# Four conditional residual layers: choosing layer 2's code piece once per tile

## The edit

The choice among the four pieces moves from inside a half to the level of the tile, as a tree: one adapter or two, then the slots. Each piece holds both halves. The matmuls and their order, the waits and the signals stay, and so does the number of matmuls in the code.

```diff
-            def layer2_half(t, variant, n, adapter_next):
-                for v in range(4):
-                    with pe.If(variant % 4 == v):
-                        for k in range(K):
-                            if n == 0 and adapter_next and k in (ROW_BLOCK, CAST_BLOCK):
...
-                            for i, (xp, wp) in enumerate(PASSES):
...
+            def layer2_pure(t, variant, slot, adapter_next):
+                for n in range(HALVES):
+                    cols = slice(n * BANK, n * BANK + BANK)
+                    for k in range(K):
+                        maxima_between(t, variant, n, k, adapter_next)
+                        for i, (xp, wp) in enumerate(PASSES):
+                            last = nc.tensor.matmul(psZ[:, cols], xT[1][:, xp, k, :], weights2(slot, wp, k, n),
+                                                    start=k == 0 and i == 0, stop=k == K - 1 and i == 2)
+                last.then_inc(l2_done, 1)
+            def layer2_mixed(t, variant, first_slot, adapter_next):
...
+                            for h, slot in enumerate((first_slot, 1 - first_slot)):
+                                rows = slice(h * C, h * C + C)
+                                last = nc.tensor.matmul(psZ[rows, cols], xT[1][:, xp, k, rows], weights2(slot, wp, k, n),
...
+            def maxima_between(t, variant, n, k, adapter_next):
+                if n == 0 and adapter_next and k in (ROW_BLOCK, CAST_BLOCK):
+                    with pe.If(variant > 3):
...
+                    with pe.If(variant < 4):
+                        pe.sem_inc(trow_done if k == ROW_BLOCK else tcast_done, 1)
...
-                layer2_half(t, variant, 0, x1_next)
-                layer2_half(t, variant, 1, x1_next)
+                kind = variant % 4
+                with pe.If(kind < 2):
+                    for slot in range(2):
+                        with pe.If(kind == slot):
+                            layer2_pure(t, variant, slot, x1_next)
+                with pe.If(kind > 1):
+                    for slot in range(2):
+                        with pe.If(kind == slot + 2):
+                            layer2_mixed(t, variant, slot, x1_next)
```

More of the change, by code:

```diff
@@ L1420, in layer2_first @@
+            def maxima_between(t, variant, n, k, adapter_next):
+                if n == 0 and adapter_next and k in (ROW_BLOCK, CAST_BLOCK):
+                    with pe.If(variant > 3):
+                        if k == ROW_BLOCK:
+                            next_row(t)
+                        else:
+                            next_cast(t)
+                    with pe.If(variant < 4):
+                        pe.sem_inc(trow_done if k == ROW_BLOCK else tcast_done, 1)
             def layer2_first():
```

## What the kernel has to compute

```python
x = x + einsum('bct,bcd->bdt', x, W0[adapter])                    # layer 0
x = x + x @ W1.T + 0.5 * (x @ A1[label]) @ B1.T                   # layer 1
x = x + einsum('bsi,boi->bso', x, W2[adapter])                    # layer 2, 16 adapters
x = x + x @ W3.T + 2 * gated_low_rank(x, A3, B3, language)        # layer 3, top 2 of 8 experts
```

## Baseline

| | |
|---|---|
| time, median of 3 runs | 1279.93 us (1279.79 to 1281.74) |
| time of the profiled execution | 1279.74 us |
| its span in the profile | 1278.0 us |
| TensorE matmul busy | 1217.6 us, 95% |
| VectorE busy | 686.8 us, 54% |
| ScalarE busy | 538.2 us, 42% |
| granted TensorE clock, mean | 0.989 |

### Profiler output for the unedited kernel

How to read it: one execution, slowest core, us unless ns; L and a number is a source line. 1 busy time by engine, 2 the same in 40 slices (tenths; PEclk the granted TensorE clock), 3 DMA queues, 4 the chain that set the end, 5 groups by cost and what they waited for, 6 DMA issues and landing times.

```text
span 1278.0 us, 22922 instructions
## 1 busy us (share of the span) xinstructions
PE 1217.6 (95%) x6727; PEld 589.0 (46%) x6728; DVE 686.8 (54%) x1673; ACT 538.2 (42%) x614; POOL 44.8 (4%) x71
## 2 busy tenths in 40 slices
PE   3779999999999999999998999999999999999998
PEld 1334444444444544444444444444444444444443
DVE  5864476344646435664764546435546446355462
ACT  5763455125344116534555344126253225162441
POOL 0100000000000000000000000000000000000000
PEclk9879999999999999999999999999999999999999
DMA  7603564437354346635555353346363264463611
GB/s 276 242 1 52 182 194 88 83 67 214 65 183 83 67 96 189 204 66 188 174 124 182 70 186 75 77 112 175 67 202 65 63 189 93 83 198 83 185 30 34
DMA packets 214151, 159.86 MB, mean 125 GB/s; under 512 B 195984, under 2 KB 196112, under 8 KB 204912
## 3 DMA queue, kind: packets, MB, share of 16 engines
q1 hardware_dynamic: 205488, 96.64, 34.2%
q10 hardware_dynamic: 8640, 62.92, 12.8%
HBM read 95.57 MB, written 16.78 MB: 88 GB/s over the span
## 4 chain that ended last, share of the span: by engine, by line
PE 81%; DMA 3%; ACTq 3%; ACT 3%; DVE 2%; issue 2%; DVEq 0%; SPq 0%
PE psY L1273 43%; PE psZ L1409 22%; PE psY L1288 4%; PE psZ L1220 3%; PE psZ L1415 3%; DMA x2T<-parts 3%; PE psS L1256 3%; PE psS L1264 2%; ACTq L565 1%; ACT parts L506 1%; ACTq L540 1%; ACT w L469 1%; DVE w L802 1%; DVE parts L874 1%; ACT x2T L513 0%
## 5 line engine op out<-in xcount | busy, mean ns | idle before, releaser
L1273 PE MATMUL psY<-w,x1T 128*128 128x512 f16 x1584 | 354.0, 382 | 0.6 <-DVE w L802 0.6
L1273 PE MATMUL psY<-w,x3T 128*128 128x512 f16 x1488 | 329.9, 379 | 3.4 <-DVE xs L889 3.4
L1409 PE MATMUL psZ<-w,x2T 128*128 128x512 f16 x1296 | 289.0, 379 | 4.2 <-DMA x2T<-parts 4.0
L1273 PEld LDWEIGHTS psY<-w,x1T 128*128 128x128 f16 x1584 | 152.7, 99 | 178.3 <-issue 6.1
L1273 PEld LDWEIGHTS psY<-w,x3T 128*128 128x128 f16 x1488 | 143.0, 98 | 184.3 <-DVE xs L889 14.6
L1409 PEld LDWEIGHTS psZ<-w,x2T 128*128 128x128 f16 x1296 | 124.2, 98 | 153.0 <-issue 7.0
L874 DVE SCALAR_TENSOR_TENSOR parts<-xs,scale,parts 128x1024 f16<-128x1024 f32 x96 | 123.3, 1284 | 103.6 <-ACT parts L506 103.6
L802 DVE SCALAR_TENSOR_TENSOR w<-raw,wscale,w 128x2048 f32 (+1 forms) x64 | 148.0, 2352 | 41.0 <-ACT w L462 41.0
L462 ACT ACTIVATE w<-raw,wscale 128x2048 f32 (+1 forms) x64 | 124.7, 1994 | 63.7 <-DVE wscale L715 52.9
L506 ACT ACTIVATE parts<-xs,scale 128x1024 f16<-128x1024 f32 x96 | 110.2, 1148 | 67.0 <-DVE scale L841 57.0
L513 ACT ACTIVATE x3T<-xs 128x1024 bf16<-128x1024 f32 x30 | 31.7, 1057 | 236.6 <-DVE xs L902 236.6
(11 more groups left out here) (187 smaller groups left out, 782.1 us busy)
## 6 DMA issues: line engine op xcount, KB each, us to landing
raw<-in_W ACTq DMA_DIRECT2D x60, 1024.0 KB, 7.5
xs<-in_x SPq DMA_DIRECT2D x64, 256.0 KB, 3.5
out<-xs SPq DMA_DIRECT2D x62, 256.0 KB, 3.0
w<-in_W SPq DMA_DIRECT2D x8, 1024.0 KB, 9.4
raw<-in_W SPq DMA_DIRECT2D x4, 1024.0 KB, 11.7
w<-in_W SPq DMA_DIRECT2D x64, 16.0 KB, 2.1
w<-in_A SPq DMA_DIRECT2D x1, 640.0 KB, 4.0
w<-in_A SPq DMA_DIRECT2D x1, 544.0 KB, 12.4
```

The lines of the kernel that those rows point to most:

```text
L1273: nc.tensor.matmul(psY[:, n * BANK:n * BANK + BANK], xt[:, xp, k, :], w[:, wp, k * D + n * BANK:k * D + n * BANK + BANK], start=(k == 0 an ...
L1409: last = nc.tensor.matmul(psZ[:, cols], xT[1][:, xp, k, :], weights2(v, wp, k, n), start=start, stop=stop)
```

## Expected

The prediction took TensorE to bound this stretch, with the skips hidden. From 1279.9 us it took off 0.0 to 0.5 us for selection after late waits, giving 1279.8 us, range 1278.0 to 1281.8.

## Measured

Run time went up by 0.6%.

The change made the kernel slower. Six executions of each gave a median of 1287.87 us (1283.39 to 1290.66) after and 1280.54 us (1277.54 to 1282.02) before; the ratio is 1.006, with a 95% interval of 1.0044 to 1.0075. The profiled execution of after took 1283.39 us, the fastest of its six, with a span of 1281.6 us against 1278.0.

What follows compares the result with a forecast made beforehand.

Steps and rivals of the forecast that it cites:

- The work and a tile in the loop stay as they are, so nothing is won there.: Layer 2: same multiplies and loads in the same order; a one-adapter tile takes 10.36 us for 48 matmuls, nearly nothing on the path.
- The sequencer runs ahead of the array and the skips are hidden.: At a two-adapter tile's start, weight loads paused 0.42 us for issue, yet TensorE showed no idle time, so skips cost nothing.
- About six skipped pieces become two, and the choice at the half boundary goes away: Layer 2's selection: choosing once per tile rather than once per half cuts sequencer work; whether TensorE shows it was the question.
- The strongest slower way: At a tile's end, jumping both two-adapter pieces pauses TensorE about 0.42 us in 31 tiles: 13 us, 1293 us; slower: 0.08.
- A gain of up to 0.5 us in the selection after a late transpose.: Layer 2's start: 0.52 us of issue after the transpose landed, some four times, perhaps a quarter saved, about 0.5 us.

## Review

### Why the prediction was wrong

The prediction was 1279.8 us, with 0.85 for no change; the kernel went from 1280.54 to 1287.87 us, 0.6% slower. The main cause: on the first passes over layer 2's code, TensorE's sequencer jumps to code that it has only just requested, and TensorE stands still until it arrives, 1.54 and 2.15 us before layer 1's first matmuls in one trace of after, and 2.00, 2.27 and 1.29 us in another, where before has no pause at all. In the first of these traces, the fastest execution, the two places cost 4.0 of the 4.4 us lost between the first tiles.

- *The work and a tile in the loop stay as they are, so nothing is won there.* Right: a one-adapter tile takes 10.36 us before and after.
- *"The sequencer runs ahead of the array and the skips are hidden."* This is the step that failed. It was read from tiles in the middle of the run, where no code is requested any more (none from 170 to 1225 us), and then used for all tiles. The sequencer, which reads the code, runs only about 2 us ahead of the array (a block of code is requested at 125.96 us, TensorE runs dry at 128.09), and TensorE goes on only 3.7 to 4.0 us after the request in that trace. On a first pass the difference is a pause.
- *About six skipped pieces become two, and the choice at the half boundary goes away: pure saving.* The jump at the half boundary did a useful thing. As the request times read, it took the sequencer into the next block of code, and so the block after that was requested at 121.96 us, 5.1 us before the sequencer went into it. With whole-tile pieces this happens at the tile's end and the code is needed at once. Shown by restoring the jump: the tree of the change chosen once per half took 1279.61 us, ratio 0.9994, with no pause; whole-tile pieces behind four plain tests, without the tree, kept pauses of 1.57 and 2.12 us and took 1284.35 us. And the kernel before, with one jump added at the tile's end over 192 matmuls that never run, took 1291.08 us, with pauses of 3.41 and 4.55 us in the same two places, though its jump at the half was still there. Read so, an early request helps only if it brings the code that the tile's end jumps to.
- *The strongest slower way: the longer skip starves the sequencer, 0.42 us in each of 31 tiles, 1293 us, given 0.08.* The right kind of cause with the wrong count and size: two or three pauses of 1.3 to 2.3 us, only in the loop's first passes. The 0.42 us at hand was a pause in the weight loads while a piece was selected, not the price of fetching code.
- *A gain of up to 0.5 us in the selection after a late transpose.* It didn't come: one such selection took 0.66 us in place of 0.52, and the idle time in front of layer 2 grew from 5.9 to 7.2 us.
- *What no step held: the clock.* After a pause the granted clock is 0.50 in some executions, for about 3.4 us, and the matmuls there cost some 1.7 us more (5.57 us in place of 3.88). With three pauses of 5.56 us in all, the clock fallen after two of them, two more fallen stretches elsewhere, and a wait for the DMA before one tile's layer 2 that was 1.9 us longer, one execution came to 1293.22 us; with two pauses and no fall, another came to 1283.39. The usual 1287 to 1289 lies between. The two traces bound it; no execution at the median itself was traced.

What stays open: why some executions show a third round of requests, and how much of the tree's further 4 us over the four plain tests that explains; why no pause follows at the end of the last tile, where the jump over the unread pieces is made for the first time as well, in the changed kernel (requests 9.3 and 2.4 us ahead) and in the one with the added jump; and how much of the recovery with the choice per half is due to the jump at the half and how much to the shorter way at the tile's end. That the pauses are code arriving late is shown by their times against the requests and by moving and making them; that requests are made on entering a block, for the next one, is how the times read, and was not tried by itself.

### What to carry to other kernels

A jump over code that is never run can still decide when the code behind it is requested. Before pieces of code are made longer or jumps fewer, ask what each jump leads to the first time, and look at the first passes of a loop and at code that runs once, since tiles in the middle, where no code is requested any more, cannot show it. Keep the way from a chosen piece to the code behind it short; a jump half way may ask for that code early, though it was not tried without shortening the way. And price each late fetch as the pause plus the slower clock that may follow it.

### What the runs showed of the hardware

- Code arrives in packets of 16,384 bytes, whose transfer takes about 1 us (922 ns and 880 ns for the two that TensorE waited for in after), yet TensorE resumed 3.68 and 4.03 us after the transfer began.
- A loop of some 950 instructions brought requests for code in its first passes only and none from 170 to 1225 us; but one of the two traces of the changed kernel has three further requests, at 201.94, 215.26 and 219.08 us.
- Behind pauses of 2.00 and 2.27 us in one trace the granted clock was 0.50 in place of 1.00 for about 3.4 us, and not always so: it stayed at 1.00 after both pauses (1.54 and 2.15 us) of another trace, and with four plain tests it fell behind the second (2.12 us) only. Behind the longest, 4.55 us with the added jump, it was 0.50 for some 6.7 us.
